# An attention and butterfly-FFN block: 128-row selection products, unread products in the prologue, and a new order of some steps

### Which function is being tuned?

```python
scores = einsum('bhtd,bhsd->bhts', q, k) * scale        # causal and key padding masks
out = softmax(scores) @ v
x = x + tanh(g_xattn) * (out @ Wo.T + bo)
h = layernorm(x) @ W_exp + b_exp
h = butterfly(h, up_weights)          # ten stages of 2x2 mixes
h = gelu(h + up_bias)
h = butterfly(h, down_weights)
x = x + tanh(g_ffn) * (h @ W_con + b_con + down_bias)
```

### What does the change do?

The selection tiles and the factor tiles are used over all 128 rows; rows that a step doesn't need are cleared to 0 in the selection and hold 1 in the factors. For that VectorE writes both tiles at its start, and SyncE waits for this before it loads them. Four batches of products, WARM, are added in TensorE's list; no engine reads their results. For the first stack, the pad row is sent behind the key rows of the first four heads, and the query rows of these heads ahead of half of the keys' rows of the next four. ROWS' arithmetic goes from VectorE to GpSimd (RB), a statistics step (LX of batch 1) goes later, some of GpSimd's down steps (DST) go from ahead of the first group into the fills of groups 0 to 3. In the last but one group, the scores of the last maxima are woven with the first six entries of the attention list, and the fills of the last batch are spread over one group more.

```diff
-    order = [("WT", 0, 1), ("CT", 0, 0), ("LX", 0, 0), ("LV", 0, 0), ("XN", 0, 0), ("KP", 0, 0),
-             ("WT", 0, 0), ("XT", 0, 0), ("PADB", 0, 0), ("QP", 0, 0), ("STK", 0, 0), ("KA", 0, 0)]
-    order += dst[:12] + [("PAD", 0, 0), ("GATE", 0, 0), ("LATE", 0, 0), ("WT", 0, 2)]
-    order += steps("EW", 0, 4) + [("FT", 0, 0), ("WT", 0, 3)]
+    order = [("WARM", 0, 0), ("WT", 0, 1), ("WARM", 0, 1), ("CT", 0, 0), ("LX", 0, 0), ("LV", 0, 0), ("XN", 0, 0), ("KP", 0, 0),
+             ("WT", 0, 0), ("WARM", 0, 2), ("XT", 0, 0), ("PADB", 0, 0), ("QP", 0, 0), ("STK", 0, 0), ("KA", 0, 0)]
+    order += dst[:8] + [("PAD", 0, 0), ("GATE", 0, 0), ("LATE", 0, 0), ("WT", 0, 2)]
+    order += steps("EW", 0, 4) + [("FT", 0, 0), ("WT", 0, 3), ("WARM", 0, 3)]
...
-    order += [("MX", 0, 0)] + ahead[:LAG] + [("MR", 0, 0), ("KP", 0, 1), ("QP", 0, 1), ("STK", 0, 1), ("LX", 1, 0),
-                                             ("ROWS", 0, 0), ("KB", 0, 0)]
+    order += [("MX", 0, 0)] + ahead[:LAG] + [("MR", 0, 0), ("KP", 0, 1), ("QP", 0, 1), ("STK", 0, 1), ("ROWS", 0, 0), ("KB", 0, 0)]
...
-    fill[0] = (sel[1:3] + [("LV", 1, 0)] + sel[3:5] + [("XN", 1, 0)] + sel[5:] +
+    fill[0] = (sel[1:3] + [("LX", 1, 0), ("LV", 1, 0)] + sel[3:5] + [("XN", 1, 0)] + sel[5:] +
...
-               ust[:6] + [("MP", 0, 0)])
+               ust[:6] + [("RB", 0, 0), ("MP", 0, 0)])
...
-    fill[0] = weave(fill[0], dst[12:14])
-    fill[1] = weave(fill[1], dst[14:16])
-    fill[3] = weave(fill[3], dst[16:18])
-    late = dst[18:]
+    fill[0] = weave(fill[0], dst[8:9])
+    fill[1] = weave(fill[1], dst[9:13])
+    fill[2] = weave(fill[2], dst[13:16])
+    fill[3] = weave(fill[3], dst[16:20])
+    late = dst[20:]
...
-            fill[n] = out + [("LV", p + 3, 0), ("MP", b, 0), ("YN", p, 0)] + steps("BASE", b, NT)
-            fill[n + 1] = [("YT", p, 0), f1[:NI // 2], f1[NI // 2:]]
+            fill[n] = out + [("LV", p + 3, 0), ("MP", b, 0), ("YN", p, 0)]
+            fill[n + 1] = steps("BASE", b, NT) + [("YT", p, 0), f1[:NI // 2]]
+            fill[n + 2] = [f1[NI // 2:]]
...
+        if n == NQ - 2:
+
+            order += weave(a[:6], m)
+            a, m = a[6:], []
...
-        esel = Vs[1][0:66].rearrange("p t h c -> p (t h c)")[:, 0:2 * (LOW - 1) * P].rearrange(
+        esel = Vs[1][:, :, :, :].rearrange("p t h c -> p (t h c)")[:, 0:2 * (LOW - 1) * P].rearrange(
...
+        warm = rest[:, 0:T // 2].bitcast(BF16)
...
-            return wlow[row:row + (64 >> k), off:off + n].rearrange("p (w t n) -> p w t n", w=2, t=NI)
+            return wlow[:, off:off + n].rearrange("p (w t n) -> p w t n", w=2, t=NI), slice(
+                row, row + (64 >> k))
...
+            sp.wait_ge(select_cleared, 2)
             load("select", esel[0:64, 0:2 * (LOW - 2), :], select_in[0:64, 0:2 * (LOW - 2), :])
...
+                    if b > 0 or i > 0:
+                        load_pad()
...
                                              kp[64 * q:64 * q + 64, part, :]).then_inc(
                                                  stack_loaded[0][q], 16)
-                        sp.wait_ge(q_split, 1)
-                        load_first_q(sp, range(len(TERMS)))
+                                if (q, r) == (0, len(TERMS) - 1):
+                                    load_pad()
+                                elif (q, r) == (1, HALF - 1):
+                                    sp.wait_ge(q_split, 1)
+                                    load_first_q(sp, 0)
+                        load_first_q(sp, 1)
...
+                elif name == "RB":
+
+                    pool.wait_ge(loaded["rows"], 48)
+                    pool.wait_ge(tanh_ready, 1)
+                    link(pool.tensor_tensor(rows[:, 2, :], rows[:, 2, :], mp[:, 1, :], ALU.add))
+                    link(pool.tensor_scalar(rows[:, 2, :], rows[:, 2, :], tg[:, 3:4], None, ALU.mult))
+                    pool.tensor_scalar(rows[:, 1, :], rows[:, 1, :], tg[:, 2:3], None,
+                                       ALU.mult).then_inc(tanh_ready, 1)
...
+            dve.memset(warm, 1.0).then_inc(warm_ready, 1)
...
+            dve.memset(esel, 0.0).then_inc(select_cleared, 1)
+            dve.memset(wlow, 1.0).then_inc(select_cleared, 1)
...
-                elif name == "ROWS":
-
-                    dve.wait_ge(loaded["rows"], 48)
-                    link(dve.tensor_tensor(rows[:, 2, :], rows[:, 2, :], mp[:, 1, :], ALU.add))
-                    link(dve.tensor_scalar(rows[:, 2, :], rows[:, 2, :], tg[:, 3:4], None, ALU.mult))
-                    dve.tensor_scalar(rows[:, 1, :], rows[:, 1, :], tg[:, 2:3], None,
-                                      ALU.mult).then_inc(tanh_ready, 1)
...
+                if name == "WARM":
+
+
+                    if i == 0:
+                        pe.wait_ge(warm_ready, 1)
+                    elif i == 3:
+                        pe.wait_ge(k_split, 1)
+                    w, v, count = ((warm[:, 0:P], warm[:, 0:T], 6), (warm[:, 0:P], warm[:, 0:T], 3),
+                                   (wraw[:, 1, 0, 0:P], wraw[:, 1, 0, :], 3),
+                                   (kp[:, 0, 0:P], kp[:, 0, :], 4))[i]
+                    for _ in range(count):
+                        pe.matmul(OACC[:, 0:v.shape[1]], w, v, start=True, stop=True)
...
-                    row = 64 * (b == LOW - 2)
...
-                                            esel[row:row + (64 >> b), 2 * b + bit, :],
+                                            esel[:, 2 * b + bit, :],
                                             v[:, :, :, :, bit], start=(bit == 0), stop=(bit == 1))
```

More of the change, by code:

```diff
@@ L193, in flamingo_block @@
     KROWS = 16 * len(TERMS)
+    HALF = len(TERMS) // 2
     SCALE = float(HD) ** -0.5
@@ L322, in flamingo_block @@
         q_rounded, k_rounded = sem("q_rounded"), sem("k_rounded")
+        warm_ready = sem("warm_ready")
+        select_cleared = sem("select_cleared")
         xn_ready, var_ready, std_ready = sem("xn_ready"), sem("var_ready"), sem("std_ready")
@@ L373, in wait_stack, with load_first_q @@
                             16 * (2 * len(TERMS) + 1 + (2 if b < 2 else 0)))
[L375 to L381, removed]
+        def load_first_q(eng, q):
+            for r in range(len(TERMS)):
+                eng.dma_start(Qs[0][HD * r:HD * (r + 1), 4 * q:4 * q + 4, :],
+                              qp[64 * q:64 * q + 64, TERMS[r][0], :]).then_inc(
+                                  stack_loaded[0][q], 16)
         def bias_of(name, b, i):
@@ L439, in _ @@
                 for w, src in enumerate((up_w, dn_w)):
-                    load("wlow", wlow_of(k)[:, w],
+                    factors, used = wlow_of(k)
+                    load("wlow", factors[used, w],
                          src[k].rearrange("(t q u) a c -> q t (u a c)", t=NI, u=1 << k))
@@ L492, in _, with load_pad @@
                                      ).then_inc(done, 16)
[L493 to L496, removed]
+                    def load_pad():
+                        sp.wait_ge(pad_ready, 1)
+                        sp.dma_start(Ks[b % 2][KROWS:KROWS + 1, heads, :],
+                                     padb[b:b + 1, :].unsqueeze(1).to_broadcast([1, H // 2, T])
+                                     ).then_inc(done, 16)
+                    if b > 0 or i > 0:
+                        load_pad()
                     sides = ((Ks[b % 2], kp, k_split, 1), (Qs[b % 2], qp, q_split, 0))
@@ L1049, in transposes @@
                 fill(ins, *key)
-            pe.wait_ge(loaded["ident"], 16)
             for name, b, i in order:
-                if name == "WT":
+                if name == "WARM":
[8 more added lines that the diff above has]
+                        pe.matmul(OACC[:, 0:v.shape[1]], w, v, start=True, stop=True)
+                elif name == "WT":
+                    if i == 1:
+                        pe.wait_ge(loaded["ident"], 16)
                     pe.wait_ge(loaded[f"w{i}"], 16)
@@ L1136, in _ @@
                     n = 1 << b
-                    row = 64 * (b == LOW - 2)
                     for w, at in ([(w, 16 * n * w) for w in range(2)] if b < LOW - 2 else [(i, 0)]):
-                        v = wlow_of(b)[:, w].rearrange("q t (u a c) -> q t a u c", a=2, c=2)
+                        v = wlow_of(b)[0][:, w].rearrange("q t (u a c) -> q t a u c", a=2, c=2)
                         for bit in range(2):
                             ins = pe.matmul(dst[:, at:at + 2 * NI * n],
-                                            esel[row:row + (64 >> b), 2 * b + bit, :],
+                                            esel[:, 2 * b + bit, :],
                                             v[:, :, :, :, bit], start=(bit == 0), stop=(bit == 1))
```

### What did one profiled run look like?

How to read it: one execution, slowest core, us unless ns; L and a number is a source line. 1 busy time by engine, 2 the same in 40 slices (tenths; PEclk the granted TensorE clock), 3 DMA queues, 4 the chain that set the end, 5 groups by cost and what they waited for, 6 DMA issues and landing times.

```text
span 479.3 us, 6520 instructions
## 1 busy us (share of the span) xinstructions
PE 400.1 (83%) x2012; PEld 227.3 (47%) x2012; DVE 284.1 (59%) x980; ACT 205.3 (43%) x346; POOL 183.0 (38%) x317
## 2 busy tenths in 40 slices
PE   4658689678678898698999988889998798698897
PEld 2344354345234464353367554334675343257456
DVE  2738774867999867965464589853648743105001
ACT  4410331336845534355553344556335566422320
POOL 8699940515174379512421134431213312210200
PEclk9857755979887789779999999999999799799999
DMA  8934495390028205719100039740000000000001
GB/s 263 168 108 128 65 159 132 59 123 2 0 71 112 88 3 73 105 28 105 46 12 12 25 57 121 91 45 1 24 23 4 0 1 1 2 11 12 22 2 44
DMA packets 30431, 28.13 MB, mean 59 GB/s; under 512 B 6706, under 2 KB 29688, under 8 KB 30268
## 3 DMA queue, kind: packets, MB, share of 16 engines
q1 hardware_dynamic: 29084, 26.60, 31.5%
q0 software_dynamic: 768, 0.59, 0.6%
q10 hardware_dynamic: 544, 0.52, 0.4%
HBM read 12.62 MB, written 2.10 MB: 31 GB/s over the span
## 4 chain that ended last, share of the span: by engine, by line
PE 55%; DVE 25%; ACT 7%; issue 4%; DMA 3%; SPq 3%; POOL 2%; ACTq 0%; DVEq 0%; POOLq 0%
PE ps_misc L1264 12%; PE ps_misc L1254 12%; DVE ps_sm L918 6%; PE ps_oacc L1227 5%; PE ps_st L1207 5%; PE ps_sm L1183 5%; PE ps_misc L1077 3%; PE ps_misc L1048 3%; PE ps_misc L1141 3%; PE ps_misc L1244 3%; ACT probs L759 2%; DVE rest L867 2%; ACT L759 2%; SPq L504 2%; PE ps_misc L1088 1%
## 5 line engine op out<-in xcount | busy, mean ns | idle before, releaser
L918 DVE CUSTOM_DVE_ANT_0 ps_sm<-ps_sm,tri 128x384 f32<-128x384 f32 (+3 forms) x256 | 120.1, 514 | 59.2 <-PE ps_sm L1183 58.3
L644 POOL TENSOR_SCALAR_AFFINE_SELECT probs<-probs 128x256 f32<-128x256 f32 (+1 forms) x160 | 60.5, 383 | 234.4 <-ACT probs L759 231.5
L759 ACT ACTIVATE probs<-ps_st 128x512 f32<-128x512 f32 x160 | 90.2, 597 | 85.2 <-PE ps_st L1207 83.9
L1183 PE MATMUL ps_sm<-stack 97*128 97x384 bf16 (+3 forms) x256 | 66.5, 326 | 12.1 <-DVE rowmax L918 7.0
L1207 PE MATMUL ps_st<-stack 100*128 100x512 bf16 (+3 forms) x256 | 62.9, 325 | 14.3 <-ACT probs L759 9.4
L1254 PE MATMUL ps_misc<-xnT,Wu 128*128 128x512 f32 x128 | 58.2, 600 | 4.0 <-ACT hT L776 3.4
L1264 PE MATMUL ps_misc<-Wd,hT 128*128 128x256 f32 x256 | 58.9, 386 | 0.8 <-ACT hT L776 0.8
L1264 PEld LDWEIGHTS ps_misc<-Wd,hT 128*128 128x128 f32 x256 | 48.7, 193 | 10.0 <-issue 1.7
L1227 PE MATMUL ps_oacc<-probs,Vs 128*32 128x256 f32 (+3 forms) x512 | 49.9, 489 | 1.9 <-POOL probs L644 1.5
L1183 PEld LDWEIGHTS ps_sm<-stack 97*128 97x128 bf16 x256 | 23.9, 103 | 53.3 <-issue 21.4
L984 DVE TENSOR_TENSOR ob<-ps_misc,X 128x256 f32<-128x256 f32 x16 | 6.8, 424 | 63.7 <-PE ps_misc L1264 63.7
(11 more groups left out here) (144 smaller groups left out, 575.7 us busy)
## 6 DMA issues: line engine op xcount, KB each, us to landing
stack<-kp SPq DMA_DIRECT2D x42, 128.0 KB
stack<-qp SPq DMA_DIRECT2D x42, 128.0 KB
ctxA<-in_ctx_dram SPq DMA_DIRECT2D x8, 512.0 KB, 6.9
X<-in_x_dram SPq DMA_DIRECT2D x4, 512.0 KB, 4.6
out_dram<-ob SPq DMA_DIRECT2D x16, 128.0 KB, 1.7
Wu<-in_L_ffn_W_exp_dram SPq DMA_DIRECT2D x1, 1024.0 KB, 8.9
Wd<-in_L_ffn_W_con_dram SPq DMA_DIRECT2D x1, 1024.0 KB, 10.4
stack<-kp SPq DMA_DIRECT2D x12, 64.0 KB, 2.6
```

What stands on the lines that cost most here:

```text
L644: pool.affine_select(out=v, in_=v, compare_op=ALU.is_ge, fill=0.0, base=0, pattern=[[0, nblk], [1, P]], channel_multiplier=-1).then_inc(ma ...
L759: act.activation(probs[:, T * (n % P_RING):T * (n % P_RING) + T], ST[n % ST_RING][:, :], ACT.Exp, scale=SCALE).then_inc(exp_done, 1)
L918: ins = dve.tensor_tensor_reduce(out=SM[n % SM_RING][:, at:at + w], in0=SM[n % SM_RING][:, at:at + w], in1=tri[:, T - w:T], scale=1.0, sca ...
L1183: ins = pe.matmul(SM[n % SM_RING][:, at:at + w], Qs[b % 2][0:KROWS + 1, hh, P * qt:P * qt + P], Ks[b % 2][0:KROWS + 1, hh, 0:w], start=Tru ...
```

### How fast was the old version?

| quantity | value |
|---|---|
| median of three runs | 481.0 us (480.63 to 482.9) |
| the profiled execution | 481.05 us, span 479.3 us |
| mean granted TensorE clock | 0.893 of full speed |
| TensorE products busy | 400.1 us, 83% of the span |
| VectorE busy | 284.1 us, 59% |
| ScalarE busy | 205.3 us, 43% |
| GpSimd busy | 183.0 us, 38% |

### What did the forecast say?

The prediction took TensorE at a low clock to bound the selection stage, with VectorE's chain the bound once rows are filled. Gains sum to about 19 us, less 3 to 4 us, giving 465 us, between 457 and 473 us.

### Faster or slower?

Run time went down by 0.76%.

The changed kernel takes 476.77 us (475.0 to 482.56, ten runs) against 480.99 us before: a ratio of 0.9924, with an interval of 0.99 to 0.9947. It is faster by 0.8%, where 3.3% was forecast.

What follows compares the result with a forecast made beforehand.

Steps and rivals of the forecast that it cites:

- Few rows keep the clock down, so 128 rows halve the selection products, 7 to 9 us: Selection stage: with all rows filled, about 19 us of TensorE products halve at 2.4 GHz, gaining 7 to 9 us.
- The gap ahead of these products, about 2 us: Before the selection products: moving ROWS and LX out of the 5.10 us gap adds about 2 us.
- The first scores start 4 us earlier, and the clock gives 2 to 3 us more: Prologue: earlier query rows start scores about 4 us earlier; unread products holding the clock up give projections 2 to 3 us.
- I take 3 to 4 us back: Deduction of 3 to 4 us for VectorE's limit in the next groups and down steps ahead of GpSimd's masks.
- the way to a slower time: Groups 0 to 3: seven moved down steps delay masks and PV, clock stays low; near 484 us, slower given 0.03.
- The wait for the last maxima goes, 3 to 4 us: Last two groups: the wait of 4.24 us for the last maxima should go, gaining 3 to 4 us.

### Why was the prediction wrong?

The forecast was 465 us, between 457 and 473 us; the kernel took 476.77 us. The main cause is that the 10.9 us won up to 68 us are lost again by 168 us: TensorE then waits for a load of context rows that is queued behind four loads of factors, and GpSimd's moved down steps hold up the work of VectorE. With both put right, and all else of the change in place, the kernel took 463.7 us. In what follows, the lead at a group is how much earlier than in the kernel before its step of row maxima runs, in the profiled executions.

*Few rows keep the clock down, so 128 rows halve the selection products, 7 to 9 us.* The first half holds: with few rows the granted clock was 0.50 through 11 us in which TensorE was busy without a gap, with 128 rows 0.88. The second half is the step that failed first: the stage gave 2.3 us (8.6 us ahead where the products that had 8 rows start, 10.9 us at the maxima behind the last of them). Four products of 512 columns took 3.94 us over 2 rows at 1.2 GHz and 3.79 us over 128 rows at 2.4 GHz. Their moving operand is read in steps of 16 bytes; read in one run, four such products took 2.13 us at a granted 0.88. I had compared them with a projection that reads its columns in a run (3.68 against 1.90 us), which is no measure for them. The Trainium skill, page "SBUF — State Buffer", section "Door 1: The DMA port swizzle", states that SBUF has lines of 16 bytes and that reads which go to a new line each time pay a penalty; the 2.13 against 3.79 us agree. With the products over few rows again and all else left, the kernel took 475.12 us against 475.27 us, each known to about 3 us: no worth of the rows shows in the time. In both, TensorE then waits for the load told of below, 1.03 us over few rows and 5.35 us over 128 rows.

*The gap ahead of these products, about 2 us.* It was worth more: the wait of 5.10 us became 0.72 us when a statistics step (LX) and the arithmetic on the bias rows (ROWS) left VectorE's list there.

*The first scores start 4 us earlier, and the clock gives 2 to 3 us more.* The first scores started at 31.48 instead of 33.75 us, 2.3 us earlier. The clock gave part of its term: from 30 to 35 us it was granted at 1.00 instead of 0.50, and the eight products behind the first scores took 1.89 instead of 3.51 us. It had fallen again by the projections, which took 3.68 us as before. There the kernel was 4.2 us ahead, where 6 to 7 us were counted. No run took the unread products out alone, so what they gave, apart from the shorter wait for the first scores, is open.

*I take 3 to 4 us back.* This is the term that sank the sum: 11.6 us were lost, from 10.9 us ahead at group 2 to 0.7 us behind at group 14. The prediction looked only at VectorE and GpSimd for what would come next, not at the load. The context rows of the next batch landed at 75.8 us, 15.4 us after their issue, because the 2 MB of factors were ahead of them in the queue; TensorE waited 5.35 us, and the products behind ran at a lower clock (3.07 us for a projection that took 1.90 us before). The lead at group 3 was 4.3 us. In the kernel before this load landed just as late after its issue (15.2 us), but ahead of its use, so that no wait showed it. With the load issued first, upon the kernel with the down steps back, it landed after 6.1 us and the time went from 473.0 to 463.7 us. What the load's place alone gives in the changed kernel was not tried. That this kernel came within 2 us of the forecast is chance: the selection stage gave 2.1 us in it instead of 7 to 9, and the 3 to 4 us counted as lost were not lost (11.4 us ahead at group 2 and at group 14).

*Down steps ahead of masks cost some of it, as the way to a slower time.* That GpSimd's moved steps cost time was named and is real, though not enough to make the kernel slower: with the steps back a lead of 4.3 us stayed to the last groups, and the time was 473.0 us instead of 475.27 us. But it acts mostly through VectorE, not through masks and PV as was named: between the maxima of groups 4 and 5 VectorE was busy 24.50 us instead of 21.40 us, with slower operations beside GpSimd (812 against 692 ns, and 567 ns before), while it waited 0.7 us for the base rows, which began 4.6 us later. What the later masks cost by themselves was not separated. The Trainium skill, page "SBUF — State Buffer", section "SBUF: two separate sides", states that VectorE and GpSimd share a pair of ports, which one instruction holds to its end; these longer times agree with it, but no run took that cause by itself.

*The wait for the last maxima goes, 3 to 4 us.* This held, and it is all that is left: the changed kernel is 0.7 us behind at group 14 and 3.6 us ahead at the end, and with the last groups ordered as before it took 481.12 us.

### What carries over to other kernels?

Before a stage is made faster, look at when the data of the next stage lands, not only at who waits today: a load that lands shortly before its use is the next bound, and its place in the queue can be worth more than the stage (463.7 against 473.0 us here). When a product is timed against another, compare how the moving operand is read, and only then the clock. A gain in the middle is kept only if the engine that bounds the following stage is not given more work.

### What did the runs show of the hardware?

The granted clock stayed at 0.50 through 11 us in which TensorE was busy all the time mostly with products over 2 to 4 rows, while the same list over 128 rows was granted 0.88. And the clock was worth almost nothing to products whose moving operand is read in steps of 16 bytes: four of 512 columns took 3.94 us over 2 rows at 1.2 GHz and 3.79 us over 128 rows at 2.4 GHz. Read in one run of columns over 128 rows, they took 2.13 us at a granted 0.88 and 3.21 us at 0.58.
